# Rotary attention with each head's scores in a tile of 32 rows, two heads at a time

**Profile.** How to read it: one execution, slowest core, us unless ns; L and a number is a source line. 1 busy time by engine, 2 the same in 40 slices (tenths; PEclk the granted TensorE clock), 3 DMA queues, 4 the chain that set the end, 5 groups by cost and what they waited for, 6 DMA issues and landing times.

```text
span 278.0 us, 4711 instructions; the slowest of 8 cores (273.3 to 278.0 us)
## 1 busy us (share of the span) xinstructions
PE 243.8 (88%) x1757; PEld 199.5 (72%) x1765; DVE 188.9 (68%) x406; ACT 124.8 (45%) x246; POOL 109.5 (39%) x104
## 2 busy tenths in 40 slices
PE   0699898699999999993899699999988399999995
PEld 0687665477788888893494467776748398999994
DVE  2759867767896687672885656864675968854473
ACT  1348963243443445231303427567525227666441
POOL 6333804401997343201040033262603506988400
PEclk9999999799999999999799779999999989999999
DMA  6999100780032323348000000000009501562001
GB/s 146 285 303 322 51 4 0 199 264 0 2 113 59 113 63 111 89 133 232 2 0 0 0 2 0 4 4 0 2 5 293 211 2 55 173 171 60 0 2 38
DMA packets 10166, 24.42 MB, mean 88 GB/s; under 512 B 1824, under 2 KB 3360, under 8 KB 10016
## 3 DMA queue, kind: packets, MB, share of 16 engines
q1 hardware_dynamic: 10144, 24.13, 29.2%
HBM read 23.86 MB, written 0.26 MB: 87 GB/s over the span
## 4 chain that ended last, share of the span: by engine, by line
PE 40%; DVE 9%; ACT 2%; issue 1%; DVEq 0%; ACTq 0%
PE psum L70 8%; PE psum L71 7%; PE psum L72 7%; PE psum L1366 4%; PE psum L1339 3%; PE psum L1381 2%; PE psum L1368 2%; PE psum L1341 1%; PE psum L1369 1%; PE psum L760 1%; PE psum L79 1%; PE psum L1390 1%; PE psum L1315 1%; DVE x_ms L934 1%; ACT a_prob L1067 1%
## 5 line engine op out<-in xcount | busy, mean ns | idle before, releaser
L163 POOL TENSOR_TENSOR ring_lo<-ring_raw,ring_hi 128x256 fp32r<-128x256 f32 (+1 forms) x73 | 81.6, 1145 | 111.3 <-ACT ring_hi L157 84.8
L70 PE MATMUL psum<-x_xT_hi,ring_hi 128*128 128x256 f32 (+1 forms) x166 | 57.5, 346 | 5.2 <-DVE x_gat L690 4.6
L71 PE MATMUL psum<-x_xT_lo,ring_hi 128*128 128x256 f32 (+1 forms) x166 | 54.2, 326 | 0.0
L72 PE MATMUL psum<-x_xT_hi,ring_lo 128*128 128x256 f32 (+1 forms) x166 | 54.1, 326 | 0.0
L625 ACT ACTIVATE x_sil<-psum 128x256 f32<-128x256 f32 (+1 forms) x41 | 18.8, 468 | 51.2 <-PE psum L72 50.0
L716 DVE TENSOR_TENSOR x_h_lo<-x_h,x_h_hi 128x256 fp32r<-128x256 f32 (+1 forms) x41 | 40.5, 988 | 1.2 <-ACT x_h_hi L639 1.1
L690 DVE TENSOR_TENSOR x_gat<-psum,x_sil 128x256 f32<-128x256 f32 (+1 forms) x41 | 21.5, 526 | 26.0 <-PE psum L72 23.5
L70 PEld LDWEIGHTS psum<-x_xT_hi,ring_hi 128*128 128x128 f32 x166 | 32.1, 194 | 7.8 <-issue 4.8
L157 ACT ACTIVATE ring_hi<-ring_raw 128x768 fp32r<-128x768 f32 x41 | 33.7, 840 | 3.0 <-DMA ring_raw<-in_f 3.0
L72 PEld LDWEIGHTS psum<-x_xT_hi,ring_lo 128*128 128x128 f32 x166 | 31.8, 192 | 2.8
L71 PEld LDWEIGHTS psum<-x_xT_lo,ring_hi 128*128 128x128 f32 x166 | 32.0, 193 | 2.3
(11 more groups left out here) (300 smaller groups left out, 464.0 us busy)
## 6 DMA issues: line engine op xcount, KB each, us to landing
ring_raw<-in_f SPq DMA_DIRECT2D x41, 384.0 KB, 5.1
l_rope<-in_rope SPq DMA_DIRECT2D x1, 1090.0 KB, 11.6
e_sel<-in_sel SPq DMA_DIRECT2D x1, 800.0 KB, 13.8
l_w_raw<-in_w SPq DMA_DIRECT2D x1, 768.0 KB, 6.3
con<-in_con SPq DMA_DIRECT2D x1, 528.5 KB, 8.4
x<-in_x SPq DMA_DIRECT2D x2, 256.0 KB, 4.3
a_w_raw<-in_w SPq DMA_DIRECT2D x1, 512.0 KB, 7.3
e_sel<-in_sel SPq DMA_DIRECT2D x1, 512.0 KB, 9.3
```

What stands on the lines that cost most here:

```text
L70: pe.matmul(out, w_hi, x_hi, start=first, stop=False, skip_group_check=True)
L71: pe.matmul(out, w_hi, x_lo, start=False, stop=False, skip_group_check=True)
L72: return pe.matmul(out, w_lo, x_hi, start=False, stop=last, skip_group_check=True)
L163: last = pool.tensor_tensor(self.of(c).lo[:, part], self.of(c).raw[:, part], self.of(c).hi[:, part].bitcast(f32), ALU.subtract)
```

**Timings so far.**

| profiled execution | value |
|---|---|
| its time, its span on core 0 (slowest) | 279.76 us, 278.0 us |
| PE, PEld, DVE, ACT, POOL busy | 88%, 72%, 68%, 45%, 39% |
| PE in the chain that ended last | 40% |
| L1198 maxima of 128x512, x24 | 15.6 us busy, 687 ns each |
| L1067 exponentials of 128x512, x24 | 14.3 us busy, 597 ns each |
| four query copies of 128x256 on ScalarE in a row (L1056, round 1) | 1.57 us |
| split of the maxima (L1207 to L1213), first round | 155.19 to 156.03 us |
| first matmul of `keys`, round 0 | 156.85 us |

**Reference program.**

```python
xn = rms_norm(x, w)
q, k, v = (xn @ wq + bq), (xn @ wk + bk), (xn @ wv + bv)      # each (b, s, 16 heads, 16)
q, k = apply_rope(q), apply_rope(k)
scores = einsum('bshd,bthd->bhst', q, k) / sqrt(16)
scores = where(causal, scores, -inf)
out = einsum('bhst,bthd->bshd', softmax(scores), v)
return out @ wo + bo + residual
```

**Modification.** Each head's product in `scores` and `keys` uses a tile of 32 rows of the array (`tile_position=(32 * h, 0)`), so the queries are stored once. A unit is one head in one bank, eight units a round instead of six for scores and for keys. Two units are issued together, into two banks. A unit of keys holds two key tiles. The program orders of the engines change with it, and the turned maxima use bank 2.

```diff
-SCORES = tuple((1, (h,)) for h in range(HPT)) + ((0, (0, 1)), (0, (2, 3)))
-KEYS = ((0, (0, 1)), (0, (2, 3)), (1, (0, 1)), (1, (2, 3)), (2, (0, 1, 2, 3)), (3, (0, 1, 2, 3)))
+SCORES = tuple((1, h) for h in range(HPT)) + tuple((0, h) for h in range(HPT))
+KEYS = tuple(((0, 1), h) for h in range(HPT)) + tuple(((2, 3), h) for h in range(HPT))
 NU = len(KEYS)
-AT_KEYS = (0, 0, 1, 1, 2, 2)
 KEY_BANKS = 3
...
     def scalar(act):
...
         def q_stacked(t):
             act.wait_ge(s["qs_psum"], t + 1)
-            if t == 0:
-                act.wait_ge(s["qs_dve"], 1)
-            for hh in range(on_act(t)):
-                last = act.activation(q_stack[t % 3][:, hh, :], q_bank(t)[:, 0:TQ], ACT.Copy, scale=head(hh))
-            last.then_inc(s["qs_act"], 1)
+            act.activation(q_stack[t % 3][:, :], q_bank(t)[:, 0:TQ], ACT.Copy).then_inc(s["qs"], 1)
...
         for t in range(NST):
-            for u in range(NU):
-                if t == LAST and u == 5:
-                    finished_hi(t - 1)
-                    finished_raw(LAST)
-                exps(t, u)
-                if u == 1 and t >= 1:
-                    finished_raw(t - 1)
-                if u == 2 and t + 2 < NST:
-                    k_stacked(t + 2)
-                if u == 3 and t + 2 < NST:
-                    q_stacked(t + 2)
-                if u == 4 and t + 1 < NST:
-                    maxima_turned(t + 1)
-                if u == 5 and 1 <= t < LAST:
-                    finished_hi(t - 1)
-                if u in (0, 5 if t < LAST else 2):
-                    stream.high(act, CH0 + 2 * t + (u > 0))
+            for u in (0, 1):
+                exps(t, u)
+            if t >= 1:
+                finished_raw(t - 1)
+            stream.high(act, CH0 + 2 * t)
+            if t == LAST:
+                stream.high(act, CH0 + 2 * t + 1)
+            for u in (2, 3, 4, 5):
+                exps(t, u)
+            if t == LAST:
+                finished_hi(t - 1)
+            for u in (6, 7):
+                exps(t, u)
+            if t + 2 < NST:
+                k_stacked(t + 2)
+                q_stacked(t + 2)
+            if t + 1 < NST:
+                maxima_turned(t + 1)
+            if 1 <= t < LAST:
+                finished_hi(t - 1)
+            if t < LAST:
+                stream.high(act, CH0 + 2 * t + 1)
+        finished_raw(LAST)
         finished_raw(LAST + 1)
...
     def vector(dve, add_experts):
...
         for t in range(NST):
-            for u in range(NU):
-                if t + 1 < NST:
-                    for m in range(NU):
-                        if AT_KEYS[m] == u:
-                            maxima(t + 1, m)
-                    if u == 2:
-                        maxima_split(t + 1)
-                if u == 3:
-                    if t >= 1:
-                        scaled(t - 1)
-                    else:
-                        residual()
-                if u == 4 and t + 2 < NST:
-                    q_stacked(t + 2)
-                if u == 5 and t >= 1:
-                    low(t - 1)
+            if t + 1 < NST:
+                for m in range(NU):
+                    maxima(t + 1, m)
+                maxima_split(t + 1)
+            if t >= 1:
+                scaled(t - 1)
+                low(t - 1)
+            else:
+                residual()
...
     def tensor(pe):
...
-        def scores(t, m):
-            slot, hh = SCORES[m]
-            if m == 0:
-                pe.wait_ge(s["qs_act"], t + 1)
-                pe.wait_ge(s["qs_dve"], dve_stacks(t))
-            if NU * t + m >= 2:
-                pe.wait_ge(s["max"], NU * t + m - 1)
...
+        def scores(t, pair):
+            if pair == 0:
+                pe.wait_ge(s["qs"], t + 1)
+                if t >= 1:
+                    pe.wait_ge(s["mT"], t)
+            if NU * t + 2 * pair >= 2:
+                pe.wait_ge(s["max"], NU * t + 2 * pair)
+            units = (2 * pair, 2 * pair + 1)
+            for m in units:
+                slot, h = SCORES[m]
+                pe.matmul(score_bank(m), q_stack[t % 3][rows_of(h), slot * P:(slot + 1) * P], k_stack[t % 3][rows_of(h), 0:(slot + 1) * per_slot * P],
+                          start=True, stop=False, tile_position=(32 * h, 0), skip_group_check=True)
+            for m in units:
+                slot = SCORES[m][0]
+                pe.matmul(score_bank(m)[:, slot * per_slot * P:], identb, conb[:, M_Q + slot * per_slot * P:M_Q + (slot + 1) * per_slot * P],
+                          start=False, stop=True, skip_group_check=True).then_inc(s["score_psum"], 1)
...
+        def keys(t, pair):
+            if pair == 0:
+                pe.wait_ge(s["mT"], t + 1)
+            if t == 0 and pair == 1:
+                pe.wait_ge(s["v_sb"], 1)
+            if NU * t + 2 * pair + 1 >= KEY_BANKS:
+                pe.wait_ge(s["prob"], NU * t + 2 * pair + 2 - KEY_BANKS)
+            units = (2 * pair, 2 * pair + 1)
+            jj, q0 = KEYS[units[0]][0], first_query(units[0])
+            for at, j in enumerate(jj):
+                for u in units:
+                    h = KEYS[u][1]
+                    pe.matmul(key_bank(t, u)[:, at, :], k_stack[t % 3][rows_of(h), j * P:(j + 1) * P], q_stack[t % 3][rows_of(h), q0:],
+                              start=(at == 0), stop=False, tile_position=(32 * h, 0), skip_group_check=True)
+            for u in units:
+                h = KEYS[u][1]
+                pe.matmul(key_bank(t, u), conb[rows_of(h), M_ONE:M_ONE + P], mT[t % 2][rows_of(h), q0:].unsqueeze(1).broadcast_to([32, len(jj), TQ - q0]),
+                          start=False, stop=False, tile_position=(32 * h, 0), skip_group_check=True)
+            later = conb[:, M_K + jj[0] * P:M_K + (jj[-1] + 1) * P].rearrange("p (j q) -> p j q", j=len(jj))
+            for u in units:
+                pe.matmul(key_bank(t, u)[:, :, 0:P], identb, later, start=False, stop=True, skip_group_check=True).then_inc(s["key_psum"], 1)
...
         for t in range(NST):
-            for u in range(NU):
-                keys(t, u)
-                for m in range(NU):
-                    if t + 1 < NST and AT_KEYS[m] == u:
-                        scores(t + 1, m)
-                if u == 0 and t >= 1:
-                    weighted(t - 1, NT - 1)
-                if u == 1 and t + 2 < NST:
-                    keys_stacked(t + 2)
-                if u == 2 and t >= 1:
-                    sums(t - 1)
-                if u == 2 and t + 2 < NST:
-                    queries_stacked(t + 2)
-                if u >= 3:
-                    weighted(t, u - 3)
-                if u == 4 and t + 1 < NST:
-                    maxima_turned(t + 1)
+            keys(t, 0)
+            if t + 1 < NST:
+                scores(t + 1, 0)
+            if t >= 1:
+                weighted(t - 1, NT - 2)
+                weighted(t - 1, NT - 1)
+            keys(t, 1)
+            if t + 1 < NST:
+                scores(t + 1, 1)
+            keys(t, 2)
+            if t + 1 < NST:
+                scores(t + 1, 2)
+            if t >= 1:
+                sums(t - 1)
+            weighted(t, 0)
+            weighted(t, 1)
+            keys(t, 3)
+            if t + 2 < NST:
+                keys_stacked(t + 2)
+            if t + 1 < NST:
+                scores(t + 1, 3)
+            if t + 2 < NST:
+                queries_stacked(t + 2)
+            if t + 1 < NST:
+                maxima_turned(t + 1)
```

More of the change, by code:

```diff
@@ L63 @@
 C_ID, C_TRI, C_AVG, C_DIAG, C_RST, C_HEAD, C_EPS, C_PICK, C_FOLD0, C_FOLD1, C_N = 0, 128, 256, 384, 640, 1152, 1156, 1157, 1161, 1169, 1185
-R_KC, R_KS, R_QC, R_QS, R_SUM, R_HEAD, R_N = 0, 512, 1024, 1536, 2048, 2176, 2180
-M_ID, M_ONE, M_Q, M_K, M_N = 0, 128, 640, 1152, 1664
+R_KC, R_KS, R_QC, R_QS, R_SUM, R_N = 0, 512, 1024, 1536, 2048, 2176
+M_ID, M_ONE, M_Q, M_K, M_N = 0, 128, 256, 768, 1280
 def mm3(pe, out, w_hi, w_lo, x_hi, x_lo, first, last):
@@ L963 @@
 A1_SEMS = ("x_in stats moments var_eps ln_var rstd0 chain xr xhat xsum xT_psum xT_hi xT_lo "
-           "k_psum q_psum v_psum v_sb pad k_prod q_prod k_rot q_rot rot_hi rot_lo ks_psum ks qs_psum qs_act qs_dve "
+           "k_psum q_psum v_psum v_sb pad k_prod q_prod k_rot q_rot rot_hi rot_lo ks_psum ks qs_psum qs "
            "score_psum max parts mT_psum mT key_psum prob ot_psum o_raw sum_psum recip o_t o_hi o_lo wo_psum x_out")
-def first_query(j):
-    return 0 if j < NT // NS else P
 def rotary_attention(nc, ctx, kept, x, xo, psum, con, conb, s, weights, stream):
@@ L990, in rotary_attention @@
     k_stack = [sb(f"k_stack{i}", [P, T], f32r) for i in range(3)]
-    q_stack = [sb(f"q_stack{i}", [P, HPT, TQ], f32r) for i in range(3)]
+    q_stack = [sb(f"q_stack{i}", [P, TQ], f32r) for i in range(3)]
     vs = sb("vs", [P, NT, H1, 32])
-    prob = [sb(f"prob{i}", [P, T]) for i in range(NU)]
+    prob = [sb(f"prob{u}", [P, len(jj), TQ - P * (jj[0] // (NT // NS))]) for u, (jj, _) in enumerate(KEYS)]
```

(81 more changed lines are left out.)

**Estimate beforehand.** TensorE was taken to bound the attention rounds before, with PE and VectorE alternating after. 279.4 + 2.2 (two full rounds) + 0.5 (first scores) + 1.5 (last round) = 283.6 us, taken as 283, range 275.5 to 288.

**After the run.** Change in run time: +7.8%.

The changed kernel takes 301.19 us, the median of 4 runs (300.78 to 301.84), against 279.5 us before. The ratio is 1.0776, with a 95% interval of 1.0747 to 1.0806: 21.7 us slower. In what follows, an execution in which the cores of one die ran at a lower clock than the rest, 10 to 21 us longer, counts in a median but not in a ratio that has an interval.

A forecast was written before the change was run, and what follows sets the result against it.

The forecast's parts named there:

- The direction: Whole kernel: slower than before, given a chance of 0.61, against 0.27 for faster and 0.12 for the same.
- TensorE loses 2 to 3 us of work a round: Attention rounds: fewer weight loads and two heads streaming side by side take 2 to 3 us off TensorE, leaving about 8.
- fewer weight loads: Attention rounds: weights of ones and of the mask go from sixteen each to eight each, saving 1.7 us a round.
- The pairs side by side: Attention rounds: two heads stream together in keys and scores, part of the 2 to 3 us less TensorE work.
- The hand-overs make a full round 11.7 us, 1.1 more in each of two: Full attention rounds: TensorE and VectorE alternate instead of overlapping, giving 11.7 us a round, 1.1 more in each of two.
- The step-by-step chain: Full attention round, counted from the end of the split through product, copies, exponentials, keys, scores and maxima: 12.1 us.
- The wait that was named: Within a round: reciprocal's product, ScalarE's copies and exponential 2 delay the third pair of keys, bank freed 6.2 us after the split.
- The first scores cost 0.5 us more: Ahead of the rounds: first scores start 1 us earlier, their alternation with the maxima costs 1.5, together +0.5 us.
- The saved query copy: Ahead of the rounds: with one query copy the first scores start 1 us earlier.
- The alternation of scores and maxima: First scores, ahead of the rounds: taking turns with the maxima costs 1.5 us.
- The first round comes out even: Round 0, mostly at the lower clock before: less TensorE work gains what waits lose, 0 us.
- The last round costs 1.5 us more, as exponentials wait behind the reciprocal: Last attention round: finished_hi waits for the reciprocal ahead of exponentials 6 and 7, +1.5 us.

**Why the prediction was wrong.**

**The direction was right, the size was not.** 283 us was forecast, 301.2 us measured. The step that failed is one that the sum took for granted: that TensorE's clock in the rounds would be what it was before. The durations of the rounds were added up at full clock, and the risk of less dense work on TensorE was given no price.

**The main cause** is that the clock, once down, hardly rose again in the rounds. It was 0.50, 0.61, 0.72 and 0.50 in the four, against 0.73, 1.00, 1.00 and 1.00 before, and they took 61.7 instead of 44.5 us. What that is worth: with unread products put into TensorE's waits, and nothing else changed, the kernel took 290.4 us, 10.8 us less, although its clock was still not full. On four of its cores the clock stayed at 1.00 in the first two rounds, and these took 23.0 us together, against 32.6 us without the unread products and 20.6 us before on a core at the same clock. With more of them, on a chip where the upper level was 0.81, it lost 3.2% instead of 7.8%, which is 9 of 279 us, though the other chip may have a part in that. So an estimate is that 11 to 13 of the 21.7 us went with the clock, and the rest with the new order at any clock.

Two things in the change bear on the clock.
- Products in tiles of 32 rows between products with all 128 rows. The kernel before with only the product of ones put into a tile had a clock of 0.50 in most of its rounds, TensorE never shown idle, and took 323.0 instead of 290.6 us; with scores, keys and ones all in one tile it took 335.9 instead of 279.2 us. The changed kernel with all 128 rows put back took 291.2 us, 10.0 us less than with tiles, and its clock rose again within each round. That it is the changes of form, and not the few rows of the products in a tile, is likely but not shown.
- The waits of the new order. They are where the clock fell: with all 128 rows put back it still fell near the turnings, and with the waits filled, tiles kept, four cores held 1.00 for two rounds.

The two gains of about 10 us are not two parts of one sum, as each acts through the same clock. Why the clock stays down while the profile shows TensorE busy is open beyond this.

**The Trainium skill bears on the first.** "TensorEngine Tiling (Array Packing)", section Tiling Modes, Key Properties: "Changing tiling mode (not just tile) drains the TensorE". The traces agree: the next product started 0.09 to 0.15 us later at each change, at the clock of 0.50, and its weights were no longer loaded ahead of it. The changed kernel has two changes in each of eight pairs a round, so an estimate from those rows is 16 times 0.12, about 2 us a round at that clock. That the clock stays low where such changes are frequent is what the runs of this case show.

**"TensorE loses 2 to 3 us of work a round": mis-sized.** Of this, 1.7 us was to come from fewer weight loads. With all 128 rows in the new order, where only that saving is left, TensorE was busy for 9.75 us of the third round at a clock of 1.00, against 10.26 us before: 0.5 us, as most of the loads' time already ran beside products. The pairs side by side brought a little more: with unread products in the waits of both and the same clock of 0.81, tiles made a round shorter than full rows by 0.6 to 0.9 us. Together that is an estimate of 1.1 to 1.4 us. In the changed kernel itself TensorE was busy for 53.4 us of the rounds, against 43.2 us before, as each product ran at a lower clock.

**"The hand-overs make a full round 11.7 us, 1.1 more in each of two": right where the clock was full.** The step-by-step chain had come to 12.1 us; the sum took 11.7 without saying why. In the kernel with the waits filled, on the cores that held 1.00, the second round took 11.8 us, against 10.9 before. The unread products are in it, so that it agrees this closely is partly luck. With all 128 rows and no pairs side by side the second and third rounds took 12.5 us each at 1.00, against 10.9 and 10.3: 1.6 and 2.1 us more. The wait that was named is there: in the changed kernel the third round's chain ran from the reciprocal over its product, ScalarE and the exponentials to the second pair of keys, and the third pair began 5.8 us behind the split, where 6.2 was forecast. But that round took 14.6 us, as the clock fell behind this point. How the costs divide among the pairs, the place of the stream copies and the later reciprocal was not taken apart.

**"The first scores cost 0.5 us more": the number came out by luck.** The first maxima were turned at 156.60 instead of 156.10 us. But the two cores compared did not begin alike. From the first product that stacks the keys to the turning it was 10.8 us (145.80 to 156.60) against 8.7 (147.38 to 156.09), 2.1 us more, and so it was on every core (2.1 to 2.7 us). The saved query copy brought nothing: the first scores came 2.8 us behind that product, before 2.9. The alternation of scores and maxima cost 2.1 us instead of 1.5. In its waits TensorE was busy for 0.83 of 2.60 us just ahead of the turning, and the clock left 1.00. It did so before as well (0.54 from 156.1 to 160 us), only there it came back.

**"The first round comes out even": wrong.** It took 16.0 instead of 12.5 us. Before, the clock rose in the middle of this round (0.73 on its mean); after, it did not. At a clock of 1.00 it would not have been even either: 11.2 us with the waits filled, against 9.7 us before.

**"The last round costs 1.5 us more, as exponentials wait behind the reciprocal": wrong in size and place.** It took 14.5 instead of 10.8 us, 3.7 us more, at a clock of 0.50 instead of 1.00, and the projection behind it, still partly at the lower clock, 2.1 us more. ScalarE did wait 2.7 us for the product of that reciprocal, but the exponentials behind it then waited 0.4 us more for TensorE's masks, so it held nothing up. What did was the wait at the start of the round: the third pair of keys began at 210.26 us, 6.5 us behind the turning, behind the previous reciprocal, three stream copies and three exponentials.

**What to carry to other kernels.**

A sum of durations holds only at the clock at which they were read: where a change makes TensorE's work thinner, by waits or by smaller products, price the stage at both levels of the clock. Here products with all rows stood behind every pair of tiles, as the masks did; that costs two changes of form a pair and kept the clock down. Whether tiles pay where many of their products follow one another was not run. A busy share of 100% does not show that the clock will rise. And compare a stage by its own start and end on each core, not by the clock time on the two slowest ones.

**What the runs showed of the hardware.**

- A change between 32 rows and all 128 rows delayed the next product by 0.09 to 0.15 us at the clock of 0.50, and its weights were loaded with it instead of 0.21 us ahead. With 32 such changes a round, and TensorE shown as busy for 8.00 of 8.00 us, the clock was at 0.50 for most of 72 us.
- Tiles did not take the clock down at once: with unread products in the waits four cores kept 1.00 for 23 us of rounds with tiles.
- The upper level differed between the chips of these runs: 1.00 where the kernel before took 279.2 and 279.5 us, 0.81 on two other chips from the attention on (on one of them on some cores only), where the same kernel took 290.7 and 290.6 us. "TensorE: Matmul & The Clock Gate" of the Trainium skill, section "Seeing it yourself", tells of a limiter that takes a whole die to 13/16 of the clock (0.8125) once three of its cores run dense matmuls. The rows at 0.81 agree with its level. But where it took 279.5 us the kernel before had 1.00 in the last three rounds with all eight cores at work, and on one of the other chips cores 0 and 1 of a die had a mean clock of 0.96 and 0.98 in an execution in which cores 2 and 3 had 0.88.
